# Attention, routing and end of an attention and mixture-of-experts kernel rebuilt

## The diff under test

- Attention: the product of x and context is made head by head, 32 matmuls with 33 columns (32 channels and a column of ones) straight into the rows of their head, and the context sums likewise; nothing is selected out of a 128x128 product any more. The weights and biases of v move from the attention matrix to a pre-scaled copy vT of the transposed context (two 128x1024 operations of ScalarE). The context loads in two halves, x in four parts, and the transposed context ahead of the expert weights.
- Out of attention: four pairs of blocks go one by one through the product, a copy to x1, the transpose of x1, a copy, and the router's product; the mean is taken out of the router's weights (rwc) in place of out of x1. The bias row of bp is added by a product with 128 rows, of which 127 are zero.
- Routing: INV holds one number (the row of the pair) in place of two.
- Tile 0 is not gathered: eight products of xn2 with one-hot matrices (pick) give it transposed. ScalarE copies its expert's weights to the slot, VectorE those of tiles 1 and 2, from an early count (expert_0). The other 22 tiles are gathered as before, in rows of 136 numbers (the exponentials of the router come along).
- The last two tiles (LATE) are not scattered: their rows in DRAM are cleared by scattering zeros earlier, and their results enter by products with matrices late_one that hold the gate at the token's place. Result buffers y grow from two to four.
- End: TensorE adds half of the gated results by products with diagonal matrices (diag), VectorE the other half; GpSimd no longer takes part.

The diff, cut to its core:

```diff
-        G = [ps[:, 2 * g:2 * g + 2, 0:2 * CW].rearrange("p k (b d) -> p k b d", d=CW) for g in range(GN)]
-        CSUM = ps[:, 4:6, :].rearrange("p k (b d) -> p (k b) d", d=D)
-
-
-        ATT = [ps[:, 4:6, 0:2 * D].rearrange("p k (b d) -> p k b d", d=D),
-               ps[:, 7, :].rearrange("p (k b d) -> p k b d", k=2, d=D)]
-        ATT_BANKS = ((4, 0, 2), (5, 2, 2), (7, 4, 4))
-        XCT = [ps[:, i, 0:2 * D].rearrange("p (b d) -> p b d", d=D) for i in range(B // 2)]
+        G = [ps[:, g, 0:GB * (HD + 1)].rearrange("p (b j) -> p b j", j=HD + 1) for g in range(GN)]
+        CSUM = [ps[:, 2 + g, 0:GB * HD].rearrange("p (b j) -> p b j", j=HD) for g in range(GN)]
...
+            for i in range(2):
+                sp.dma_start(xs[:, 2 * i:2 * i + 2, :], x[2 * i:2 * i + 2].rearrange("b n d -> n b d")).then_inc(x_in[i], 16)
+            for g in range(GN):
+                gs = slice(g * GB, (g + 1) * GB)
+                sp.dma_start(cn[:, gs, 0:D], ctxn[gs].rearrange("b n d -> n b d")).then_inc(c_in[g], 16)
+            sp.dma_start(cT, ctxT).then_inc(cT_in, 16)
...
-            pool.wait_ge(factors, 1)
-            pool.wait_ge(csum_sb, 4)
-            for g in range(GN):
-                cs = csum[:, g * GB:(g + 1) * GB].unsqueeze(1).to_broadcast([D, 2, GB, HD])
-                pool.tensor_tensor(uq[:, g], cs, bqk[:].unsqueeze(2).to_broadcast([D, 2, GB, HD]),
-                                   ALU.mult).then_inc(uq_done, 1)
-
-            for g in range(GN):
-                pool.wait_ge(attn_done, g + 1)
-                pool.tensor_tensor(t2[:, g], s[:, g], row[:, 3].unsqueeze(2).to_broadcast([D, 2, GB, HD]),
-                                   ALU.mult).then_inc(r_done, 1)
...
+                pool.tensor_tensor(t2[:, g], qsum[:, :, g * GB:(g + 1) * GB].unsqueeze(3).to_broadcast([D, 2, GB, HD]),
+                                   row[:, 1].unsqueeze(2).to_broadcast([D, 2, GB, HD]), ALU.mult).then_inc(bias_done, 1)
...
+            def clear(j):
+                pool.wait_ge(nothing_done, 1)
+                pool.indirect_dma_start(results_dram, bass.IndirectOffsetOnAxis(ap=dst_i[:, SENT + j:SENT + j + 1], axis=0),
+                                        nothing[:], None).then_inc(cleared[j], 16)
...
+            for t in range(1, SENT + 2):
                 if t + XG < T:
                     gather(t + XG)
+                elif t + XG < T + LATE:
+                    clear(t + XG - T)
...
-            for g in range(GN):
-                sc.wait_ge(xsum_sb, g + 1)
-                for h in (2, 3):
-                    hs = slice(h * HD, (h + 1) * HD)
-                    sc.copy(gsel[hs, g * GB:(g + 1) * GB].rearrange("p (k b) j -> p k b j", k=2),
-                            G[g][hs, :, :, hs]).then_inc(g_act, 1)
-
-            sc.wait_ge(csum_ps, GN)
-            for h in range(H):
-                hs = slice(h * HD, (h + 1) * HD)
-                sc.copy(csum[hs], CSUM[hs, :, hs]).then_inc(csum_sb, 1)
...
+                context_sums(g)
+            sc.wait_ge(cT_in, 16)
+            for m in range(2):
+                sc.activation(vT[:, m], cT, ACT.Identity, bias=col[:, 7 + m:8 + m],
+                              scale=col[:, 5 + m:6 + m]).then_inc(vT_done, 1)
...
+            def first_residual(i):
+                sc.wait_ge(att_ps, i + 1)
+                sc.copy(x1[:, 2 * i:2 * i + 2, :], ATT[i]).then_inc(x1_done, 1)
+
+            def transposed_residual(i):
+                sc.wait_ge(xcT_ps, i + 1)
+                sc.copy(xcT[:, 2 * i:2 * i + 2, :], XCT[i]).then_inc(xcT_sb, 1)
+
+            first_residual(0)
+            for i in range(1, 4):
+                first_residual(i)
+                transposed_residual(i - 1)
+            transposed_residual(3)
...
+            sc.wait_ge(first_expert, 1)
+            e = nc.values_load(expert_0[0:1, 0:1], engines=(sc.engine,), min_val=0, max_val=E - 1,
+                               skip_runtime_bounds_check_because="a count of at most E - 1, as some expert has tokens")
+            sc.copy(ws[:, 0, 0:UP], w_all[:, e, 0:UP]).then_inc(staged_up, 1)
+            sc.copy(ws[:, 0, UP:W3], w_all[:, e, UP:W3]).then_inc(staged_down, 1)
             transposed(0)
...
+            for i in (1, 3):
+                for b in (2 * i, 2 * i + 1):
+                    for k in range(K):
+                        sc.mul(diag[:, 2 * (i // 2) + b % 2, k, :], ident[:], gate[:, k, b:b + 1]).then_inc(diag_done, 1)
+            for i in (1, 3):
+                sc.wait_ge(summed, i // 2 + 1)
+                sc.copy(fin[:, 2 * i:2 * i + 2, :], SUM[i]).then_inc(fin_done[i], 1)
+                sc.wait_ge(fin_done[i], 1)
+                sc.dma_start(out[2 * i:2 * i + 2].rearrange("b n d -> n b d"), fin[:, 2 * i:2 * i + 2, :]).then_inc(out_done, 16)
...
+                v.tensor_copy(c33[:, gs, :, 0:HD], cn[:, gs, :].rearrange("p b (h j) -> p b h j", h=H)).then_inc(c33_done, 1)
...
+                for m in range(2):
+                    v.tensor_scalar(part(qsum[:, m], g), G[g][:, :, HD], col[:, m:m + 1], bq_sum[:, m:m + 1],
+                                    ALU.mult, ALU.add).then_inc(qsum_done, 1)
+                v.wait_ge(bc_done, 2 * (g + 1))
+                for m in range(2):
+                    last[g] = mark(v.scalar_tensor_tensor(out=s[:, g, m], in0=G[g][:, :, 0:HD], scalar=col[:, m:m + 1],
+                                                          in1=part(bc[:, m], g), op0=ALU.mult, op1=ALU.add))
+                after(last[g])
+                last[g] = mark(v.tensor_tensor(s[:, g], s[:, g], by_head(row[:, 0]), ALU.mult))
...
-                last[g] = mark(v.tensor_tensor(mv[:, g], s[:, g], by_head(row[:, 2]), ALU.mult))
-            both(lambda g: v.tensor_tensor(mr[:, g, 0], mv[:, g, 0], mv[:, g, 1], ALU.add))
-            for g in range(GN):
-                v.wait_ge(r_done, g + 1)
-                last[g] = mark(v.tensor_tensor(mr[:, g, 1], t2[:, g, 0], t2[:, g, 1], ALU.add))
-                after(last[g])
-                v.transpose(mrT[:, g].rearrange("p m b j -> p (m b j)"),
-                            mr[:, g].rearrange("p m b j -> p (m b j)")).then_inc(mrT_done, 1)
+                v.transpose(sT[:, g].rearrange("p m b j -> p (m b j)"),
+                            s[:, g].rearrange("p m b j -> p (m b j)")).then_inc(sT_done, 1)
...
+            def picks(i):
+                bs = slice(2 * i, 2 * i + 2)
+                v.tensor_tensor(pick[:, bs], lane_first[:, bs].unsqueeze(2).to_broadcast([P, 2, P]), lane_one[:],
+                                ALU.is_equal).then_inc(pick_done, 1)
...
+            for i in range(B // 2):
+                picks(i)
+
+            def stage(t, e):
+                v.tensor_copy(ws[:, t % SLOTS, :], w_all[:, e, :]).then_inc(staged, 1)
+
+            for e in range(E):
+                v.wait_ge(w_in[e], 16)
+            v.wait_ge(first_expert, 1)
+            for t in (1, 2):
+                stage(t, nc.values_load(expert_0[0:1, t:t + 1], engines=(v.engine,), min_val=0, max_val=E - 1,
+                                        skip_runtime_bounds_check_because="at most E - 1, as 2048 pairs fill 16 tiles"))
...
+            def late_ones(j):
+                v.tensor_scalar(late_one[:, j], tok_no[:], late_tok[:, j:j + 1], late_gate[:, j:j + 1],
+                                ALU.is_equal, ALU.mult).then_inc(late_one_done, 1)
...
+            late_tokens()
+            for j in range(LATE):
+                late_ones(j)
             results(T - 1)
...
+            for i in (0, 2):
+                bs = slice(2 * i, 2 * i + 2)
+                v.wait_ge(late_ps, i + 1)
+                v.tensor_tensor(base[:, i // 2], x1[:, bs], SUM[i], ALU.add).then_inc(base_done, 1)
+            for i in (0, 2):
+                v.wait_ge(base_done, i // 2 + 1)
                 v.wait_ge(res_in[i], 16)
                 for b in (2 * i, 2 * i + 1):
-                    ins = v.scalar_tensor_tensor(out=fin[:, b, :], in0=res[:, b, 0, :], scalar=gate[:, 0, b:b + 1],
-                                                 in1=x1[:, b, :], op0=ALU.mult, op1=ALU.add)
-                ins.then_inc(first_added, 1)
-            add_second(v, 2)
-            add_second(v, 3)
+                    v.scalar_tensor_tensor(out=base[:, i // 2, b % 2, :], in0=res[:, b, 0, :], scalar=gate[:, 0, b:b + 1],
+                                           in1=base[:, i // 2, b % 2, :], op0=ALU.mult, op1=ALU.add).then_inc(half_done, 1)
+                for b in (2 * i, 2 * i + 1):
+                    v.wait_ge(half_done, 2 * (i // 2) + b % 2 + 1)
+                    ins = v.scalar_tensor_tensor(out=fin[:, b, :], in0=res[:, b, 1, :], scalar=gate[:, 1, b:b + 1],
+                                                 in1=base[:, i // 2, b % 2, :], op0=ALU.mult, op1=ALU.add)
+                ins.then_inc(fin_done[i], 1)
...
+                pe.wait_ge(c_in[g], 16)
+                for h in range(H):
+                    hs = slice(h * HD, (h + 1) * HD)
```

(173 more changed lines are left out.)

429 lines of the change are left out of this document (217 added, 212 removed).

## The computation

```python
# x, ctx: (8, 128, 128); 4 heads of 32 channels; E = 8 experts, F = 512, top 2
def channel_attention(q, k, v, scale):          # attention between channels, over the 128 tokens
    scores = einsum('bhdn,bhen->bhde', qh, kh) * scale
    return einsum('bhde,bhen->bhdn', softmax(scores), vh)   # back to (b, n, c)
def xattn(q, k, v):
    att = channel_attention(q*wqg+bqg, k*wkg+bkg, v*wvg+bvg) + channel_attention(q*wql+bql, k*wkl+bkl, v*wvl+bvl)
    return 2.0 * att * wp + bp
def ffn(x):
    probs = softmax(x @ router_w.T)
    gates = the two largest probs of each token, 0 elsewhere
    for each expert e:
        y = gelu(x @ wg[e].T + wgb[e])
        out += gates[e] * ((y * (x @ w1[e].T + w1b[e])) @ w2[e].T + w2b[e])
    return out
x = x + xattn(layernorm(x), ctx, ctx)
x = x + ffn(layernorm(x))
```

## The kernel as it stood

| what | before |
|---|---|
| median of 3 runs | 130.9 us |
| the profiled execution | 130.15 us, span 128.3 us |
| granted TensorE clock, mean | 0.936 |
| busy, TensorE / VectorE / ScalarE / GpSimd | 81% / 75% / 44% / 50% |
| chain that ended last | TensorE 65%, VectorE 13%, DMA 10% |

### One profiled run, no edit

How to read it: one execution, slowest core, us unless ns; L and a number is a source line. 1 busy time by engine, 2 the same in 40 slices (tenths; PEclk the granted TensorE clock), 3 DMA queues, 4 the chain that set the end, 5 groups by cost and what they waited for, 6 DMA issues and landing times.

```text
span 128.3 us, 2405 instructions
## 1 busy us (share of the span) xinstructions
PE 103.8 (81%) x748; PEld 85.2 (66%) x748; DVE 95.6 (75%) x309; ACT 56.5 (44%) x162; POOL 64.7 (50%) x77
## 2 busy tenths in 40 slices
PE   6759999199969947899999999999999999960000
PEld 2129244076723617799999999999999999950000
DVE  5574979946499483988998899989889998642091
ACT  2124501400775005545666655566665566510070
POOL 7460243100500287748888778878878843632050
PEclk9995999968999999999999999999999999999555
DMA  2999999400030011111102111212112320001924
GB/s 68 334 412 413 426 421 415 181 5 0 0 133 30 0 26 56 49 34 50 41 23 66 41 41 51 58 42 60 42 46 41 50 52 31 20 27 35 267 100 123
DMA packets 6975, 13.83 MB, mean 108 GB/s; under 512 B 1105, under 2 KB 4306, under 8 KB 6962
## 3 DMA queue, kind: packets, MB, share of 16 engines
q1 hardware_dynamic: 4528, 9.73, 20.2%
q0 software_dynamic: 1472, 3.02, 8.7%
q10 hardware_dynamic: 962, 0.92, 2.3%
HBM read 11.12 MB, written 2.56 MB: 107 GB/s over the span
## 4 chain that ended last, share of the span: by engine, by line
PE 65%; DVE 13%; DMA 10%; ACT 3%; issue 3%; POOL 3%; DVEq 0%; ACTq 0%; POOLq 0%
PE ps L874 16%; PE ps L882 16%; PE ps L870 16%; DMA cc<-results_dram 3%; DMA xs<-x 3%; PE ps L795 3%; DMA xg<-tokens_dram,src_i 3%; PE ps L815 2%; PE ps L780 2%; PE ps L860 2%; PE ps L817 2%; DMA results_dram<-y,dst_i 2%; PE ps L832 2%; DVE mv L590 1%; DVE stats L508 1%
## 5 line engine op out<-in xcount | busy, mean ns | idle before, releaser
L428 ACT ACTIVATE act<-ps,ws 128x128 f32<-128x128 f32 x92 | 33.5, 367 | 23.7 <-PE ps L870 17.9
L745 DVE SCALAR_TENSOR_TENSOR hT<-ps,ws,act 128x128 f32<-128x128 f32 x92 | 31.5, 350 | 9.0 <-ACT act L428 3.3
L874 PE MATMUL ps<-xT,ws 128*128 128x128 f32 x184 | 35.8, 276 | 0.5 <-DVE hT L745 0.5
L870 PE MATMUL ps<-xT,ws 128*128 128x128 f32 x184 | 35.6, 275 | 0.0
L337 POOL DMA_INDIRECT results_dram<-y,dst_i x23 | 26.1, 1136 | 14.3 <-DVE y L735 9.4
L332 POOL DMA_INDIRECT xg<-tokens_dram,src_i x23 | 25.2, 1096 | 15.2 <-DVE src_i L708 8.5
L874 PEld LDWEIGHTS ps<-xT,ws 128*128 128x128 f32 x184 | 27.9, 192 | 0.8 <-DVE hT L745 0.8
L870 PEld LDWEIGHTS ps<-xT,ws 128*128 128x128 f32 x184 | 27.9, 192 | 0.0
L882 PE MATMUL ps<-ws,hT 128*128 128x128 f32 x184 | 24.4, 276 | 0.4 <-DVE y L735 0.4
L715 DVE COPY ws<-w_all 128x1672 f32 x23 | 23.8, 1033 | 1.2 <-DVE expert_i L711 0.9
L882 PEld LDWEIGHTS ps<-ws,hT 128*128 128x128 f32 x184 | 22.4, 192 | 0.6 <-DVE y L735 0.6
(11 more groups left out here) (138 smaller groups left out, 99.2 us busy)
## 6 DMA issues: line engine op xcount, KB each, us to landing
w_all<-wpack SPq DMA_DIRECT2D x8, 836.0 KB, 13.4
cc<-ctxn SPq DMA_DIRECT2D x1, 512.0 KB, 5.9
cc<-ctxT SPq DMA_DIRECT2D x1, 512.0 KB, 11.2
tokens_dram<-xn SPq DMA_DIRECT2D x2, 256.0 KB, 2.0
cc<-results_dram SPq DMA_DIRECT2D x2, 256.0 KB, 4.4
cc<-results_dram ACTq DMA_DIRECT2D x2, 256.0 KB, 4.7
out<-xn SPq DMA_DIRECT2D x4, 128.0 KB, 1.8
xg<-tokens_dram,src_i POOLq DMA_INDIRECT x23, 3.1
```

The costliest lines, as they stand in the source:

```text
L428: sc.activation(act[:, t % 2, c, :], gate_of(FC * t + c), ACT.Gelu, bias=ws[:, t % SLOTS, 2 * F + c:2 * F + c + 1]).then_inc(act_done, 1)
L745: v.scalar_tensor_tensor(out=hT[:, t % 2, c, :], in0=up_of(FC * t + c), scalar=ws[:, t % SLOTS, 2 * F + FC + c:2 * F + FC + c + 1], in1=ac ...
L870: pe.matmul(gate_of(k), ws[:, w, c * P:(c + 1) * P], xT[:, q, :], start=True, stop=True).then_inc(gate_ps, 1)
L874: pe.matmul(up_of(k), ws[:, w, F + c * P:F + (c + 1) * P], xT[:, q, :], start=True, stop=True).then_inc(up_ps, 1)
```

## Timing with the edit

The edit saved 13.4% of the run time.

The new kernel takes 112.58 us (median of 4 runs, 112.42 to 112.72), against 130.97 us (129.04 to 131.06) for the kernel before on the same chip: ratio 0.866, 95% interval 0.855 to 0.877, so 18.4 us less. A run that took over 1.5% longer than the fastest run of its kernel is left out of the ratios. The profiled execution took 112.71 us, its span is 110.9 us.

A forecast was written before the change was run, and what follows sets the result against it. TensorE was taken to pace the tiles, chains of small dependent steps the parts ahead and behind. Gains 3.5 + 2.3 + 0.3 + 1.8 + 4.3 = 12.2 us gave 118.7 us, range 114.5 to 123.5.

The forecast's parts named there:

- The attention product starts at about 22 in place of 25.5, 3.5 us gained: Attention: most selection copies, context sums, the GpSimd product and v-weight products go, so its product starts 3.5 us earlier.
- 64 short matmul instructions against 16 long ones: Attention: more, shorter matmul instructions were set against the gain as a cost, with no separate size.
- float32 bias products: Attention: these TensorE products were set against the gain as something that now may bind, with no separate size.
- From there to the router 9.6 us become 7.3: Attention product to router's last product: pairs of blocks flow through four stages, TensorE the limit, 2.3 us gained.
- The routing behind it: Routing itself: 0.3 us gained.
- Tile 0 need not wait for its gather, 1.8 us gained: Start of the tiles: without tile 0's gather wait, 1.8 us of one tile's 2.8 are gained.
- Neither thing that was to eat part of the gain: First tiles: VectorE still stages two tiles at 1.03 us each; tile 1's gather starts no earlier than tile 0's did.
- End: 13.1 us become 8.8, as the last scatter and the read-back hide behind the last two tiles: Last result to span's end: both transfers, most of the old 13.1 us with sums starting at 121.8, hide; 4.3 gained.
- the one-hot matrices come ahead of the last result: End: these matrices come in on VectorE before the last result, at about 1 us.
- Tiles untouched: First tile to last result, 49.1 to 115.2 us: TensorE sets about 2.8 us a tile, no gain counted.
- The way to a slower kernel: Short head matmuls and bias products lengthen the front 5 us, VectorE never catches up: about 132 us; slower given 0.02.
- 2.7 of 2.8 us in a tile: Tile loop: VectorE was taken as busy this long in each tile, so it could start behind and never catch up.

## Afterwards

### Why the prediction was wrong

The direction was right and the time 6 us too high: 118.7 us was forecast, in a range of 114.5 to 123.5, and 112.58 measured.

**The main cause of the outcome.** The rebuilt attention, with the way out of it and the routing, carries about 13 of the 18.4 us. With these alone new, tile 0 gathered and the end as before, the kernel took 118.21 us, against 131.31 for the kernel before. In the traces the attention product starts at 17.57 in place of 25.46 us, the router's products end at 24.24 in place of 35.09. About 9 of the 13 us are steps taken out of, or started earlier in, a chain of dependent small ones: they stay when the kernel before is given the full clock (127.28 less 118.21). The rest is TensorE's clock: 127.28 us is what the kernel before took with nothing but more products of ones in its waits, about 3.5 us less than on the same chip without them. How the 9 us divide among the single steps is read from the traces; no run puts one of these steps back by itself.

**The attention product starts at about 22 in place of 25.5, 3.5 us gained: this step failed.** It started at 17.57, 7.9 us gained: 1.2 by the clock, 1.2 by an earlier start, 2.7 in the scores and 2.8 from the softmax to the product. Three terms were mis-sized. (1) Products: the prediction counted no gain for this phase and set 64 short matmul instructions against 16 long ones as a cost. The phase ended at 10.1 in place of 12.5 us. With more products of ones alone the old products ended at 11.3, so 1.2 us are the clock. The rest is that they start earlier: x, loaded in four parts, is there for the first statistics at 3.37 in place of 4.61 us, and the first head product starts at 8.00 in place of 9.04 (no run tests the loads by themselves). The 64 short instructions were no cost: they took 1.40 us, where the 16 long ones took 2.20 at full clock. They overlap, as the four heads write four different groups of 32 output columns of the array. The clearest sign is the context sums, made in the same way: eight instructions of 128 columns took 0.43 us, where eight full-width ones take 1.06. The Trainium skill says so on the page "TensorE: Matmul & The Clock Gate", Part 3 on packing small matmuls: small matmuls placed in different 32x32 tiles of the array run concurrently, and the group of 32 partitions where the output starts is the column of the tile. The trace agrees, with 0.43 against 1.06 us. (2) The float32 bias products were feared to bind. They ran from 10.3 to 14.0 us beside VectorE's scores, and nothing waited for them. (3) The steps taken out were not added up. The scores went from 6.8 to 4.1 us (selection copies and context-sum copies of 1.5 us on ScalarE gone, a GpSimd product of 0.6 us for each half in place of one of 1.0), the way from the softmax to the product from 6.2 to 3.4 us (a product with the v weights, 1.8 us for the pair on VectorE, its sums and its GpSimd twin gone). Together 5.5 us, each readable in the trace of before.

**The clock was left out of the sum.** In the kernel before it stood at 0.50 from 10.8 to 12.5 and from 28 to 30 us, and the slices of the page show it (a 5, then 6 and 8). With the clock held, the same kernel started its attention product 1.2 us and ended its router's products 2.9 us earlier. The forecast read those durations as work.

**From there to the router 9.6 us become 7.3: near in size, and only in part for the reason given.** It became 6.7 us. But with full clock the old form takes 8.0 us (24.24 to 32.20), so the flow in four pairs is worth 1.3 us and the clock the other 1.7. The routing behind it gained 0.7 us, where 0.3 was forecast.

**Tile 0 need not wait for its gather, 1.8 us gained: right that it gains, but the size had other parts.** With tile 0 gathered again the kernel took 114.99 us, 2.4 more. In that kernel's trace the first product of the tiles came 2.8 us later, some microseconds of half clock followed the idle time, and the last result came 4.5 us later; the end gave 1.5 us back, as its last scatter landed sooner. Neither thing that was to eat part of the gain did so: VectorE's two stagings ended at 35.7, ahead of its first operation for tile 0 at 36.6, and tile 1's gather held nothing back.

**End: 13.1 us become 8.8, as the last scatter and the read-back hide behind the last two tiles: 0.7 too much, and the read-back did not hide.** It became 9.5; with the old end back the kernel took 115.93 us, 3.35 more. The last result through DRAM stood ready at 96.65, GpSimd issued it at 97.19 right behind two other scatters, and it landed only at 101.20, after 4.0 us. So the scatter was hidden, but the read-back ran in full behind the last result (101.38), with the first sum on it at 105.4. The long landing is what failed: in the traces of two other kernels with this same end the last scatter landed in 2.3 and 2.4 us, the read-back began 1.8 and 1.9 us ahead of the last result, and the end took 8.0 and 8.1 us. Why it took 4.0 us in the new kernel is open. The part that was right is that the one-hot matrices come ahead of the last result (1.54 us on VectorE; the last result is 0.5 us later for all of it). The forecast also called scatter and read-back most of the old 13.1 us; from the last result to the first sum (115.2 to 121.8) it is half.

**Tiles untouched: right.** 66.1 and 66.0 us. The way to a slower kernel, a front 5 us longer with VectorE too full to catch up, did not occur. Its "2.7 of 2.8 us in a tile" adds up the durations of single operations (1.03, four of 0.35, 0.28), which overlap; VectorE was busy 56.2 of 66.1 us, 2.4 a tile.

**Trace against median.** The forecast started from a median of 130.9 and read a trace of 130.15 us. That is most of the last microsecond between the traces' 17.4 and the measured 18.4. Why runs of the kernel before differ is not settled: those at 131 have a mean granted clock of 0.911 to 0.924, the profiled one 0.936, but one of 130.67 us has 0.949.

Errors in sum: front and routing 5.5, tile 0 0.4, end -0.7, trace against median 1.0, in all 6.2 us, against the 6.1 missed.

### What to carry to other kernels

Before costing a chain ahead of the main loop, cut it at its events and add up every operation that goes, with the waits on other engines it brought, and ask what a load in parts lets start earlier; a cautious round figure lost 4 us here. Read the granted clock stretch by stretch first: what runs at half clock behind an idle time shrinks as soon as a change, or a few products of ones, closes that idle time (about 3.5 us here without touching the work). Small products whose outputs lie in different groups of 32 partitions overlap, so don't price them one by one. A transfer at the end that one trace shows late can be early in another: here the same last scatter landed in 2.3 to 4.0 us, and the end took 8.0 to 9.5 us with it.

### What the runs showed of the hardware

- Behind an idle time of 2.7 us (22.7 to 25.46) TensorE still started at full clock, fell to half at about 26.5 and was back by 30.0; with the idle time filled it stayed full. In the new kernel without its front's products of ones, the traced run fell in the same way behind 3.58 us of idle time, and with tile 0 gathered the clock fell at the first tile, behind 2.1 us of idle time.
- The fall does not always come: runs of the same kernel before differ by 2.4 us (129.02 to 131.39) and have mean granted clocks from 0.911 to 0.949, though the time does not follow the clock in every one; those of the new kernel, with 0.996 to 1.000, differ by 0.3 us.
- Eight float32 instructions of 128 columns whose outputs lie in four groups of 32 partitions take 0.43 us, eight full-width ones 1.06. Thirty-two head instructions (128x33 out) pass in 0.57 us.
- The read-back of four 256 KB parts is slow to begin and uneven: in the new kernel it is issued at 101.20, moves nothing until about 102.0, then mostly 110 to 300 GB/s until 104, and about 400 GB/s only from 104.4 on. VectorE's first operation on it starts 4.2 us behind its issue (105.42), and TensorE waits for the last part until 107.1.
- An indirect scatter of one tile landed 2.2 us behind the start of its issue in the kernel before, and the last one of the new kernel 4.0 us; in two kernels with the same end it took 2.3 and 2.4 us.
